# New stage orders and banks on five engines, with ten warm-up products

**Profiler page.** The page is one execution under the profiler, slowest core; times in us unless marked ns, Lnnn a source line. Parts: engine busy times, 40 slices in busy tenths (PEclk is TensorE's granted clock), DMA queues, the critical chain, the costliest instruction groups (busy, mean ns, idle before and its releaser), DMA issues.

```text
span 111.0 us, 2291 instructions
## 1 busy us (share of the span) xinstructions
PE 105.2 (95%) x876; PEld 80.4 (72%) x876; DVE 86.4 (78%) x181; ACT 72.9 (66%) x130; POOL 50.8 (46%) x83
## 2 busy tenths in 40 slices
PE   6989999999996999999999999999999999999990
PEld 6968777897875466576867678567868886588860
DVE  5598783889999988999989899755687699955040
ACT  1996689975869899946396896688965254502300
POOL 6959969699395922200006231656408908100000
DMA  1999999354337004900000000000000000003232
GB/s 46 363 366 367 380 377 355 115 197 167 114 116 277 3 6 163 379 30 0 6 6 0 0 0 12 0 0 0 6 0 0 0 0 0 0 0 100 94 112 80
DMA packets 8469, 11.76 MB, mean 106 GB/s; under 512 B 713, under 2 KB 5002, under 8 KB 8458
## 3 DMA queue, kind: packets, MB, share of 16 engines
q1 hardware_dynamic: 7912, 11.09, 28.2%
q10 hardware_dynamic: 546, 0.53, 1.4%
HBM read 4.21 MB, written 1.05 MB: 47 GB/s over the span
## 4 chain that ended last, share of the span: by engine, by line
PE 83%; DMA 7%; SPq 3%; ACT 3%; issue 1%; DVE 0%
PE unit L744 28%; PE unit L844 14%; PE unit L834 9%; PE unit L818 8%; DMA cT<-ctxT 7%; PE unit L853 6%; PE unit L901 3%; PE unit L899 3%; PE unit L900 3%; PE unit L860 2%; SPq L273 2%; ACT probs L527 2%; PE unit L886 2%; PE unit L788 1%; PE unit L824 1%; PE unit L891 1%
## 5 line engine op out<-in xcount | busy, mean ns | idle before, releaser
L666 DVE TENSOR_REDUCE rowmax<-unit 128x4 f32<-128x1024 f32 x32 | 37.7, 1216 | 4.5 <-PE unit L818 4.5
L527 ACT ACTIVATE probs<-unit 128x1024 f32<-128x1024 f32 x32 | 31.4, 1029 | 5.6 <-PE unit L834 5.3
L844 PE MATMUL unit<-probs,vaug 128*32 128x256 f32 x256 | 16.7, 384 | 0.0
L432 POOL TENSOR_TENSOR un<-uT,rden 128x256 f32<-128x256 f32 x8 | 5.0, 622 | 22.8 <-DVE rden L676 22.7
L834 PE MATMUL unit<-qstack,kstack 64*128 64x256 f32 x128 | 13.8, 309 | 1.0 <-DVE rowmax L666 0.8
L834 PEld LDWEIGHTS unit<-qstack,kstack 64*128 64x128 f32 x128 | 9.2, 185 | 6.5 <-issue 2.7
L818 PE MATMUL unit<-kstack,qstack 63*128 63x256 f32 x128 | 12.7, 298 | 0.1
L818 PEld LDWEIGHTS unit<-kstack,qstack 63*128 63x128 f32 x128 | 9.1, 185 | 3.3 <-issue 1.2
L844 PEld LDWEIGHTS unit<-probs,vaug 128*32 128x32 f32 x256 | 6.9, 109 | 5.0
L744 PE MATMUL unit<-wf,x2T 128*128 128x136 f32 (+1 forms) x40 | 8.1, 344 | 0.0
L565 ACT ACTIVATE hid<-unit,half_rstd 128x256 f32<-128x256 f32 x8 | 3.8, 475 | 6.3 <-PE unit L744 6.2
(11 more groups left out here) (145 smaller groups left out, 216.8 us busy)
## 6 DMA issues: line engine op xcount, KB each, us to landing
kstack<-k_hi SPq DMA_DIRECT2D x8, 256.0 KB, 3.2
qstack<-q_hi SPq DMA_DIRECT2D x8, 256.0 KB, 3.2
xs<-x SPq DMA_DIRECT2D x4, 256.0 KB, 5.3
kstack<-k_lo SPq DMA_DIRECT2D x4, 256.0 KB, 3.9
qstack<-q_lo SPq DMA_DIRECT2D x4, 256.0 KB, 2.3
cT<-ctxT SPq DMA_DIRECT2D x3, 256.0 KB, 7.1
out<-xs SPq DMA_DIRECT2D x3, 256.0 KB, 2.1
wf<-wffn SPq DMA_DIRECT2D x1, 648.0 KB, 6.7
```

The costliest lines, as they stand in the source:

```text
L432: pool.tensor_tensor(un[:, i].rearrange("p n h d -> p h n d"), uT[:, i, :, :, 0:HD], rden[:, i].unsqueeze(3).to_broadcast([P, 2, BLK, HD]) ...
L527: act.activation(probs[:, n % NPAIR], unit[BANK["attn", b, i] // 2][:], ACT.Exp, scale=SCALE)\
L666: dve.tensor_reduce(rowmax[:, b % 2, :, :, i].rearrange("p t j -> p j t"), unit[BANK["max", b, i] // 2][:], AX.X, ALU.max).then_inc(done[" ...
L844: ins = pe.matmul(dst[QUAD * j:QUAD * (j + 1), i % 2], vaug[:, b % NVALUE, t, 4 * i + j], probs[:, n % NPAIR, j % 2, t], start=(t == 0), s ...
```

**Timings so far.**

| what | value |
|---|---|
| median of 2 runs | 114.13 us (114.11 to 114.14) |
| profiled execution: its time | 112.76 us |
| profiled execution: its span | 111.0 us |
| TensorE matmul busy | 105.2 us (95%) |
| VectorE busy | 86.4 us (78%) |
| ScalarE busy | 72.9 us (66%) |
| GpSimd busy | 50.8 us (46%) |
| granted TensorE clock | 1.0 |

**Reference program.**

```python
def xattn(query, key_value, Wq, bq, Wk, bk, Wv, bv, Wo, bo):   # 4 x 256 x 256 each, 16 heads of 16
    Q, K, V = query @ Wq.T + bq, key_value @ Wk.T + bk, key_value @ Wv.T + bv   # then split in heads
    attn = softmax(einsum('bhsd,bhtd->bhst', Q, K) / 4)
    return merge_heads(einsum('bhst,bhtd->bhsd', attn, V)) @ Wo.T + bo

def ffn(x, G, gate_w, up_w, down_w, lora_A, lora_B):           # 8 experts of 32, top 2, rank 16
    w = top2_weights(softmax(einsum('bsh,he->bse', x, G)))
    gated = silu(einsum('bsh,efh->bsef', x, gate_w)) * einsum('bsh,efh->bsef', x, up_w)
    out = einsum('bsef,bse,ehf->bsh', gated, w, down_w)
    return out + einsum('bser,bse,ehr->bsh', einsum('bsh,erh->bser', x, lora_A), w, lora_B)

x = x + xattn(layernorm(x), ctx, ...)
x = x + ffn(layernorm(x), ...)
```

**Patch.** All five strings get a new order. TensorE makes the queries of batch 0 ahead of its values and takes other banks; VectorE fills `warm` behind `kfill:0` and `st1:0`; ten warm-up products are left of thirteen; SyncE loads `c:1` third, and ScalarE's queue loads `bo` ahead of `c:0`. Waits that stood at step 0 of a batch now stand at whichever step is first in the order. The diff also adds branches for the sets `OUT_PARTS` and `DOWN_PARTS`, both empty, and stages that no string names; they are left out below, and issue no engine work, as are the three other places in the sync block with the change shown at `ks0`.

```diff
-NWARM = 13
+NWARM = 10
 ...
 KV_PARTS = (2, 3)
 GLU_PARTS = (0, 1, 2)
+OUT_PARTS = ()
+DOWN_PARTS = ()
 ...
 ORDERS = {
     "tensor": """
-        k:0@0 xT:0@1 v:0@2 q:0@1 k:1@0 mean@2 v:1@1 xT:1@0 bias@3 max:0.0@4 max:0.1@6 max:0.2@0 q:1@2 v:2@3
-        max:0.3@0 max:0.4@4 max:0.5@6 xT:2@2 k:2@3 max:0.6@0 max:0.7@4 q:2@2 max:1.0@0 max:1.1@6 xT:3@3 mrow:0@4
-        k:3@5 max:1.2@2 max:1.3@0 q:3@4 max:1.4@2 attn:0.0@6 max:1.5@0 attn:0.1@2 max:1.6@6 attn:0.2@4 max:1.7@0
-        attn:0.3@2 max:2.0@6 u:0.0@4 mrow:1@5 attn:0.4@0 max:2.1@2 attn:0.5@6 u:0.1@4 attn:0.6@0 max:2.2@2
-        attn:0.7@6 u:0.2@4 attn:1.0@0 max:2.3@2 attn:1.1@6 u:0.3@4 attn:1.2@0 max:2.4@2 attn:1.3@6 u:1.0@5
-        max:2.5@0 max:2.6@2 attn:1.4@6 o:0@4 attn:1.5@0 max:2.7@2 attn:1.6@6 u:1.1@5 max:3.0@0 max:3.1@2 mrow:2@4
-        mlow@6 v:3@5 max:3.2@2 x2T:0@4 attn:1.7@0 max:3.3@6 u:1.2@5 attn:2.0@2 max:3.4@0 u:1.3@5 max:3.5@6
-        attn:2.1@2 attn:2.2@0 low:0@4 max:3.6@2 attn:2.3@6 u:2.0@5 attn:2.4@0 max:3.7@2 attn:2.5@6 u:2.1@5
-        attn:2.6@0 attn:2.7@2 mrow:3@4 glu:0.1@6 glu:0.0@4 o:1@7 attn:3.0@0 attn:3.1@2 u:2.2@5 attn:3.2@6
-        attn:3.3@0 u:2.3@5 u:3.0@2 attn:3.4@6 attn:3.5@4 attn:3.6@0 u:3.1@2 attn:3.7@6 x2T:1@3 lT:0@0 o:2@1
-        hT:0@2 low:1@3 u:3.2@0 u:3.3@0 x2T:2@1 glu:1.0@2 glu:1.1@3 low:2@0 lT:1@1 o:3@4 glu:2.0@5 x2T:3@4 hT:1@0
-        glu:2.1@1 low:3@4 glu:3.1@5 lT:2@4 glu:3.0@0 hT:2@1 down:0@2 down:1@3 hT:3@2 lT:3@0 down:2@1 down:3.1@0
-        down:3.0@1
+        k:0@0 xT:0@1 k:1@7 q:0@0 bias@2 v:1@1 xT:1@7 mean@6 v:0@2 max:0.0@4 max:0.1@6 max:0.2@0 q:1@3 v:2@2
+        max:0.4@4 max:0.3@0 max:0.5@6 xT:2@2 k:2@3 max:0.7@4 max:0.6@0 q:2@2 xT:3@3 max:1.1@6 max:1.0@0 mrow:0@4
+        k:3@5 max:1.3@0 max:1.2@2 q:3@4 max:1.4@2 attn:0.0@6 max:1.5@0 attn:0.1@2 max:1.6@6 attn:0.2@4 max:1.7@0
+        attn:0.3@2 max:2.0@6 u:0.0@5 mrow:1@4 attn:0.4@0 max:2.1@2 attn:0.5@6 u:0.1@5 attn:0.6@0 max:2.2@2
+        attn:0.7@6 u:0.2@5 attn:1.0@0 max:2.3@2 attn:1.1@6 u:0.3@5 attn:1.2@0 max:2.4@2 attn:1.3@6 u:1.0@5
+        max:2.5@0 max:2.6@2 attn:1.4@6 o:0@4 max:2.7@0 attn:1.5@2 attn:1.6@6 u:1.1@5 max:3.1@2 max:3.0@0
+        mrow:2@4 v:3@6 x2T:0@4 mlow@5 max:3.2@0 attn:1.7@2 max:3.3@6 u:1.2@5 max:3.4@0 attn:2.0@2 u:1.3@5
+        max:3.5@6 attn:2.1@2 attn:2.2@0 low:0@4 attn:2.3@6 max:3.6@2 u:2.0@5 max:3.7@0 attn:2.4@6 attn:2.7@2
+        u:2.1@5 attn:2.5@6 attn:2.6@0 mrow:3@4 glu:0.1@5 glu:0.0@7 o:1@3 attn:3.1@0 attn:3.0@4 attn:3.2@6
+        u:2.2@2 u:2.3@2 attn:3.3@4 attn:3.5@0 x2T:1@3 u:3.0@2 u:3.1@2 attn:3.6@4 attn:3.7@0 attn:3.4@6 lT:0@3
+        low:1@2 o:2@0 hT:0@1 glu:1.1@7 x2T:2@6 u:3.2@5 u:3.3@5 lT:1@4 low:2@7 glu:1.0@5 o:3@0 glu:2.1@2 x2T:3@3
+        glu:2.0@7 low:3@6 glu:3.1@3 lT:2@6 hT:1@5 glu:3.0@7 hT:2@4 down:0@2 lT:3@7 down:1@0 hT:3@6 down:2@3
+        down:3.1@7 down:3.0@4
     """,
     "scalar": """
-        c:0 wq bo qfill:1 kfill:1 wvh khi:0 xTE:0 vE:0 n1:1 qhi:0 khi:1 kw:1 chi:2 wkh vE:1 xTE:1 chi:3 bp n1:3
-        n1:2 qhi:1 qw:1 vE:2 wfh xTE:2 khi:2 kw:2 qhi:2 qw:2 xTE:3 mrE:0 khi:3 kw:3 qhi:3 e:0.0 qw:3 e:0.1-3
-        mrE:1 e:0.4-7 e:1.0-6 mrE:2 vE:3 x2hi:0 e:1.7 x2w:0 e:2.0-2 lowE:0 e:2.3-6 mrE:3 e:2.7 th:0.1 ex:0 th:0.0
-        e:3.0-4 e:3.6 x2hi:1 e:3.5 x2w:1 lTE:0 e:3.7 lowE:1 hTE:0 ex:1 x2hi:2 x2w:2 th:1.0-1 lowE:2 lTE:1 th:2.0
-        ex:2 x2w:3 th:2.1 hTE:1 lowE:3 th:3.1 ex:3 th:3.0 hTE:2 lTE:2 hTE:3 lTE:3
+        bo c:0 qfill:1 wq wkh kfill:1 khi:0 chi:2 xTE:0 n1:1 khi:1 qhi:0 bp kw:1 n1:2 vE:1 xTE:1 wvh n1:3 vE:0
+        qhi:1 qw:1 vE:2 chi:3 xTE:2 wfh khi:2 kw:2 qhi:2 xTE:3 qw:2 mrE:0 khi:3 kw:3 qhi:3 e:0.0 qw:3 e:0.1-3
+        mrE:1 e:0.4-7 e:1.0-6 mrE:2 vE:3 e:1.7 x2hi:0 x2w:0 e:2.0-3 lowE:0 e:2.4 e:2.7 e:2.5 mrE:3 e:2.6 th:0.1
+        th:0.0 ex:0 e:3.0-3 e:3.5 x2hi:1 x2w:1 e:3.7 e:3.4 lowE:1 e:3.6 ex:1 x2hi:2 th:1.1 lTE:0 x2w:2 lowE:2
+        lTE:1 th:1.0 ex:2 x2w:3 th:2.0 lowE:3 hTE:0 th:2.1 hTE:1 ex:3 th:3.1 th:3.0 hTE:2 lTE:2 hTE:3 lTE:3
     """,
     "vector": """
-        warm edge kfill:2 st1:0 kfill:0 n1:0 st1:1 st1:3 klo:0 st1:2 ws:0 qlo:0 bw:0 wfc mx:0.0-7 wsl:0 mx:1.0-7
-        mx:2.0-1 uT:0.0 rd:0.0 mx:2.2 un:0.0 mx:2.3 uT:0.1 rd:0.1 mx:2.4 un:0.1 mx:2.5-6 x2:0 mx:2.7 uT:1.0
-        mx:3.1 mx:3.0 wlc mx:3.2-4 rd:1.0 mx:3.5 uT:1.1 mx:3.6 r1:0 rd:1.1 mx:3.7 st2:0 un:1.0-1 r2:0 uT:2.0
-        h:0.1 rd:2.0 r3:0 x2:1 st2:1 h:0.0 uT:2.1 rd:2.1 un:2.0-1 uT:3.0 rd:3.0 un:3.0 x2:2 st2:2 r1:1 r2:1 r3:1
-        uT:3.1 rd:3.1 un:3.1 h:1.0-1 r1:2 x2:3 r2:2 st2:3 h:2.0 r3:2 h:2.1 r2:3 r1:3 h:3.1 r3:3 wl:3 h:3.0 res:0
-        wh:3 res:1 res:2 res:3.1 res:3.0
+        edge kfill:0 st1:0 warm kfill:2 n1:0 st1:1 klo:0 bw st1:2 ws st1:3 qlo:0 wfc wsl mx:0.2 mx:0.0-1 mx:0.4
+        mx:0.3 mx:0.5-7 mx:1.0-7 mx:2.0-1 uT:0.0 rd:0.0 mx:2.2 un:0.0 mx:2.3 uT:0.1 rd:0.1 mx:2.4 un:0.1
+        mx:2.5-6 x2:0 mx:2.7 uT:1.0 mx:3.0-1 wlc mx:3.2-5 rd:1.0 uT:1.1 rd:1.1 mx:3.6 un:1.0 mx:3.7 r1:0 uT:2.0
+        st2:0 r2:0 un:1.1 rd:2.0 h:0.1 h:0.0 x2:1 un:2.0 st2:1 uT:2.1 r3:0 rd:2.1 un:2.1 uT:3.0 r2:1 x2:2 r1:1
+        st2:2 rd:3.0 r3:1 h:1.1 uT:3.1 rd:3.1 un:3.0-1 r2:2 r1:2 h:1.0 x2:3 st2:3 r3:2 h:2.0 r1:3 h:2.1 r2:3
+        r3:3 wl:3 h:3.0-1 res:0 wh:3 res:1 res:2 res:3.1 res:3.0
     """,
     "gpsimd": """
-        earlier ident qfill:2 qfill:0 rs1:0 ones rs1:1 rs1:3 wvl rs1:2 klo:1 clo:2 wkl xo:0 qlo:1 clo:3 xo:1 xo:2
-        qlo:2 klo:2 xo:3 klo:3 qlo:3 wfl um:0.0 um:0.1 um:1.0 x2lo:0 um:1.1 rs2:0 wl:0 um:2.0 rs2:1 um:2.1 wh:0
-        um:3.0 x2lo:1 wl:1 um:3.1 rs2:2 x2lo:2 wh:1 rs2:3 wl:2 wh:2
+        qfill:0 qfill:2 ident rs1:0 rs1:1 clo:2 ones rs1:2 klo:1 rs1:3 wkl wvl qlo:1 clo:3 klo:2 xo:0 xo:1 qlo:2
+        qlo:3 um:0.0-1 klo:3 earlier wfl x2lo:0 um:1.0-1 xo:2 rs2:0 um:2.0 rs2:1 um:2.1 wl:0 wh:0 x2lo:1 um:3.0
+        wl:1 x2lo:2 um:3.1 xo:3 rs2:2 wh:1 wl:2 rs2:3 wh:2
     """,
     "sync": """
-        x:0 wk x:1 wv x:3 wf x:2 c:2 c:1 wo ks0:0 ks1:0 c:3 qs0:0 qs1:0 ks0:1 wd ks1:1 qs0:1 qs1:1 ks0:2 ms:0
-        qs1:2 ks1:2 qs0:2 ms:1 qs1:3 ks1:3 ks0:3 qs0:3 ms:2 ms:3 out:0 out:1 out:2 out:3.1 out:3.0
+        x:0 wk x:1 c:1 x:2 c:2 wo wf wv x:3 ks1:0 ks0:0 qs0:0 qs1:0 c:3 ks0:1 ks1:1 qs0:1 qs1:1 ms:0 qs0:2 ks1:2
+        qs1:2 ks0:2 ms:1 qs1:3 ks0:3 wd qs0:3 ks1:3 ms:2 ms:3 out:0 out:1 out:3.1 out:2 out:3.0
     """,
 }
 ...
                 if name == "ks0":
                     if b >= NSTACK:
-                        wait(sp, "attn", b - NSTACK, PAIRS - 1)
+                        wait_last(sp, "attn", b - NSTACK, range(PAIRS))
 ...
                 if name == "mx":
                     wait(dve, "max", b, i)
-                    if b >= 2 and i == 0:
+                    if b >= 2:
                         wait(dve, "mrow", b - 2)
 ...
                 if name == "max":
-                    if i == 0:
-                        if b < NSTACK:
-                            wait(pe, "kfill", b)
-                            wait(pe, "qfill", b)
-                        wait_stacked(pe, "k", b)
-                        wait_stacked(pe, "q", b)
+                    if b < NSTACK:
+                        wait(pe, "kfill", b)
+                        wait(pe, "qfill", b)
+                    wait_stacked(pe, "k", b)
+                    wait_stacked(pe, "q", b)
 ...
                 if name == "attn":
-                    if i == 0:
-                        pe.wait_ge(m_stacked[b], 16)
+                    wait_in(pe, m_stacked[b])
```

More of the change, by code:

```diff
@@ L190, in xattn_moe_kernel @@
         wf_sum, low_sum, bo_terms = hid[:, 0].rearrange("p t f -> p (t f)"), low[:, 0, 0], hid[:, 1, 0]
-        hidT = [sb("hidT", [P, EF // P, S]), k_whole]
-        lT = [sb("lT", [P, S]), q_whole[:, 0]]
+        hidT = [sb("hidT", [P, EF // P, S]), k_whole] if len(DOWN_PARTS) < B else ()
+        lT = [sb("lT", [P, S]), q_whole[:, 0]] if len(DOWN_PARTS) < B else ()
+        hidT_hi, hidT_lo = [k_hi[:, n] for n in range(2)], [k_lo[:, n] for n in range(2)]
+        lT_hi, lT_lo = [q_hi[:, n, 0] for n in range(2)], [q_lo[:, n, 0] for n in range(2)]
+        lb_hi, lb_lo = sb("lb_hi", [P, D], F32R), sb("lb_lo", [P, D], F32R)
+        wd_hi, wd_lo, wo_hi, wo_lo = cT_hi[:, 0], cT_lo[:, 0], cT_hi[:, 1], cT_lo[:, 1]
+        attnT_hi, attnT_lo = wv_hi, wv_lo
         raised = {engine: {name: sem(f"{name}_by_{engine}") for name in dict.fromkeys(n for n, _, _, _ in plan(engine))}
@@ L243, in wait_evacuated @@
                 wait(engine, "x2w", b)
+                if ON.get(("x2lo", b, 0)) == "vector":
+                    wait(engine, "x2lo", b)
             if name == "low":
@@ L248, in wait_evacuated @@
             if name in ("hT", "lT"):
-                wait(engine, f"{name}E", b)
+                wait(engine, f"{name}lo" if b in DOWN_PARTS else f"{name}E", b)
             if name == "down":
@@ L453, in _ @@
                     pool.tensor_tensor(x2T_lo[b % 2][:], x2T[:, b % 2], x2T_hi[b % 2][:].bitcast(F32), ALU.subtract).then_inc(done["x2lo"], 1)
+                if name == "wdl":
```

(93 more changed lines are left out.)

**Outcome.** New time over old: 1.034, so slower.

The changed kernel takes 117.5 us (median of 11 runs, 116.15 to 118.21), the one before 113.51 us (median of 10 runs). The ratio is 1.034, with a 95% interval of 1.0285 to 1.0396: slower by over 2%.

A forecast was written before the change was run, and what follows sets the result against it. TensorE was taken to bound the kernel, its work behind the first scores fixed. The sum 114.13 + 3.4 - 1.0 - 0.4 gave about 116.1 us; the forecast was 116.0 us, range 114.6 to 117.2 us.

The forecast's parts named there:

- The late fill: At the kernel's start: warm-up starts at about 5.45 us, first key product near 9.05 us, 3.4 us late.
- The ten products: Warm-up ahead of the first key product: thirteen products took 4.64 us, so ten take about 3.6 us.
- later data removes those waits: First key product to scores: TensorE's idle time, put at 1.0 us, goes, so the scores start about 2.4 us late.
- The later gains: Behind the scores: the new order may save half of TensorE's 0.8 us idle on a row maximum, 0.4 us.
- the other reorderings and banks: Where TensorE is already dense: they should bring little; no size given.
- The prediction's own way to a slowdown beyond 2%: VectorE's late reductions keep TensorE waiting, nothing of 0.8 us returns, warm-up slower than its mean: 117.2 us; chance of slowdown 0.35.
- The base: Time of the whole kernel before the change, from which the sum starts: 114.13 us.

**Why the prediction was wrong.**

**What made the kernel slower.** Two faults in the new orders, both ahead of the first scores. VectorE fills `warm` at 4.60 us instead of 0.88 us, so TensorE's first real product starts 3.58 us late. And VectorE now makes the bias terms ahead of the low part of the first queries, at a moment when GpSimd runs 2.7 us of long operations, so that one multiply takes 2.56 us instead of 0.34 us and holds up the queries that the scores need. The scores started 4.90 us late (22.74 against 17.84 us), and everything behind them is shifted by the same amount. With the fill alone put back, the scores started 2.82 us earlier; with GpSimd's operations alone moved away, 2.63 us earlier; with both, 4.68 us. The two overlap by 0.77 us (2.82 + 2.63 - 4.68): the fill is worth 2.05 to 2.82 us and the multiply 1.86 to 2.63 us, the less when the other is mended first. These are single traces, and 0.69 us of the 2.63 us arose ahead of the multiply, mostly because the first key product ran faster there (its first reader, `k_hi`, started at 11.06 and not 11.75 us). From that reader's start to the scores GpSimd's operations cost 1.94 us with the late start and 2.13 us with the early one. With both mended, and GpSimd making the low part of the value weights ahead of that of the key weights, the kernel took 113.22 us against 112.69 us for the one before.

**The late fill: right.** The prediction said that the warm-up would start at about 5.45 us, take 3.6 us and let the first key product start near 9.05 us. It was 4.82, 4.43 and 9.25 us. The data came sooner (the moments ended at 4.63 and not 5.26 us), and the ten products ran slower than the mean of the thirteen; the two misses nearly cancel, so that 9.25 us lies so near 9.05 us is partly luck. The late fill put alone into the kernel before cost 3.1 to 4.3 us at a granted clock of 1.00, which supports this step.

**The ten products: within the scatter.** The prediction scaled the mean of thirteen products to ten and took 1.0 us off. Between the two profiled runs the saving was 0.14 us: 4.43 us for 20 instructions (4.82 to 9.25 us) against 4.57 us for 26. But the same warm-up varies by more than that from trace to trace: 26 instructions took 4.64, 5.34 and 5.45 us in three kernels, 20 took 3.93 to 4.64 us in five. The means, 5.14 and 4.43 us, are 0.7 us apart, so one pair of runs can't size this term. In the kernel before, the pace changes within the warm-up. Matmuls on `warm` in the stretches 1.10 to 2.10, 2.10 to 3.10, 3.10 to 4.10 and 4.10 to 5.10 us (busy time and count of PE and of PEld, then granted clock, DMA share and GB/s):

```profile
1.10:2.10 1.00, 1.00 (x4) 1.00 (x5) 1.00 0.19 26
2.10:3.10 1.00, 1.00 (x7) 1.00 (x6) 1.00 0.68 223
3.10:4.10 1.00, 1.00 (x7) 1.00 (x6) 1.00 1.05 348
4.10:5.10 1.00, 1.00 (x10) 1.00 (x10) 1.00 1.09 375
```

In the changed kernel the pace had not risen by 8.80 us: 4, 7, 7 and 6 in the four like stretches from 4.80 us on, and the same with the fill late in the kernel before. The changed kernel's first key product ran slowly too, 2.46 us against 1.99 us. The granted clock reads 1.00 (2.4 GHz) throughout, so these rows show the pace and not its cause. The Trainium skill, TensorE: Matmul & The Clock Gate, Part 1, says that a warm-up is a budget of time and not of matmuls, and that its turning point varies from run to run. The traces agree that it varies: with the fill first, the same 20 instructions took 3.93 us in one kernel and 4.64 us in another.

**The failed step: "later data removes those waits".** Before the change 12.17 us lay between the start of the first key product and the scores, and TensorE waited in them for `xn` and for the context. The prediction took this stretch to shrink by 1.0 us, as a later start finds all data there. It grew by 1.32 us, to 13.49 us. The two waits did go. But the prediction took TensorE's stages as the whole path, did not walk VectorE's new string, in which the bias terms and two sets of moments stand ahead of the low part of the queries, and had no term for GpSimd beside it. The missing term is the held multiply: with GpSimd's long operations moved away and VectorE's new order kept, the stretch took 10.98 us, 1.19 us less than before the change, about what was counted on. In the kernel before, with only the fill made late, it took 10.90 us. So the absorption was real, and the new order of VectorE does not undo it; what the order does is put the multiply where the scores have to wait for it. With one long GpSimd operation moved beside the bias terms of the kernel before, where they stand behind the low part of the queries, a VectorE operation took 0.9 us longer and the time did not move (112.67 against 112.69 us).

This step was 2.3 us short, the largest part of the miss; the start was 0.2 us short, and 0.4 us expected behind the scores did not come.

**The held multiply.** In the changed kernel VectorE's multiply on `wo` began 0.25 us behind a GpSimd operation and ended at 15.98 us, 0.15 us behind the last of four that ran end to end. With the fill first it took 2.74 us beside the same operations, and with them moved away 0.34 us. The data of `wo` was not the cause: it had landed 6.1 us after its issue at 3.87 us, near 10 us. The Trainium skill, SBUF — State Buffer, SBUF: two separate sides, says that VectorE and GpSimd share one pair of ports as an exclusive lock, taken for a whole instruction by whichever starts first. It concerns VectorE's operations in a 2-port mode, and those with two SBUF inputs only against a GpSimd operation that reads SBUF. The runs agree: the multiply took 2.56 us for 0.34 us; the next operation on the bias terms, with two inputs in SBUF, took 1.37 us for 0.49 us beside a GpSimd subtraction moved next to it in the kernel before. With both faults mended it took 0.49 us beside fills, which read nothing. No run looks inside the port: what is shown is the delay, and that it goes when GpSimd's operations go.

**The later gains: 0.4 us too many.** The prediction gave the later orders 0.4 us of the 0.8 us wait on a row maximum. The wait fell by 0.1 us to 0.7 us, and from the scores to the last addition the kernel gained nothing (4.90 us late at one, 4.91 us at the other). That the other reorderings and banks are worth little was right: with both faults mended and one order of GpSimd changed, about half a microsecond stays. The prediction's own way to a slowdown beyond 2%, 117.2 us, ran over VectorE's reductions keeping TensorE waiting; that did not happen, and its nearness to 117.5 us is luck.

**The base.** The sum began at 114.13 us, the median of two runs; ten runs have a median of 113.51 us, and the profiled run took 112.76 us. The measured 117.5 us lies 0.3 us above the range, and slower by 3.4% where less than 2% was forecast. The direction was right and most of the missing size came from the stretch ahead of the scores; a base 1.4 us above the profiled run hid about half of the error in the time.

**What to carry to other kernels.**

When an engine's string is reordered, walk the strings of all the engines that feed the next milestone and add up each of them, not only that of the busiest engine: here the busiest one fell behind one that stood at 78%. A late start is mostly paid for when the main engine is busy behind it (3.75 of 5.02 us with the fill late in the kernel before), though a small one can be absorbed (0.61 us in another trace of its head). So a 0.17 us fill that everything waits for belongs ahead of anything that waits for data. And before a VectorE operation on SBUF goes ahead of something urgent, look at what GpSimd runs at that moment.

**What the runs showed of the hardware.**

One 128x256 multiply from SBUF to SBUF, 0.34 us alone, took 2.56 and 2.74 us beside four GpSimd operations in a row (one of 1.27 us, then three fills of 0.52 us), although there were boundaries between them at which it could have started. Where only the fills ran beside it, it took 0.65 us in one kernel and 1.10 us in another. VectorE's operations with one input in PSUM did not stretch: in the kernel before, the two that make `q_lo` began 0.64 us into a 1.27 us GpSimd operation and took 0.88 us together, against 0.84 us beside short ones in the changed kernel. GpSimd was delayed too: where the multiply started 0.08 us ahead of its subtraction, that took 1.39 us for 1.27 us, and where the multiply took 0.65 us, one of the fills took 0.67 us for 0.52 us.
